# Batch norm's scale and shift made inside the dense stages that use them

### Which function is being tuned?

```python
def _batchnorm(h, gamma, beta):
    mu = h.mean(axis=0)
    var = h.var(axis=0)
    return gamma * (h - mu) * jax.lax.rsqrt(var + EPS) + beta
h = jax.nn.relu(x @ W_in + b_in)
for l in range(LAYERS):
    h_res = h
    h = _transformer_conv(h, src, tgt, edge_attr, Wq[l], ...)
    h = jax.nn.relu(_batchnorm(h, bn_gamma[l], bn_beta[l]))
    h = h + h_res
# then x = x + h, a layer norm, and a second network of dense layers
```

### What was edited?

The phase `batch_norm_params` is gone. Its VectorE steps, now `batch_norm_scale`, stand at the head of VectorE's list in the second and last dense stages, and its one GpSimd step at the head of GpSimd's list. ScalarE's list begins with a wait for the sixteenth VectorE step. SyncE's list, which issues the loads, is as it was. The steps themselves are the same.

```diff
-def batch_norm_params(nc, w, l):
-    with phase(nc, f"bn{l}") as ph, nc.Block() as block:
-        done, pool_done = ph.count("dve_done"), ph.count("pool_done")
-        agg = ph.sb("agg", [128, 3, 2])
-        sq = ph.sb("sq", [128, 3])
-        tmp = ph.sb("tmp", [128, 8])
-        rs = ph.sb("rs", [128, 4])
-        ratio = EDGES / NODES
-        @block.vector
-        def _(dve):
-            n = 0
-            def after(ins):
-                nonlocal n
-                n += 1
-                ins.then_inc(done, 1)
-                dve.wait_ge(done, n)
-            after(dve.bn_aggr(agg[:, 0], w.ystats[:]))
...
-            after(dve.tensor_scalar(rs[:, 0:1], tmp[:, 5:6], 0.0, EPS, ALU.max, ALU.add))
-            dve.wait_ge(pool_done, 1)
-            after(dve.tensor_tensor(w.bn[:, 0:1], w.gamma[:, l:l + 1], rs[:, 1:2], ALU.mult))
-            after(dve.tensor_scalar(w.bn_neg[:], w.bn[:, 0:1], -1.0, None, ALU.mult))
-            after(dve.tensor_tensor(tmp[:, 6:7], tmp[:, 1:2], w.bn[:, 0:1], ALU.mult))
-            after(dve.tensor_tensor(w.bn[:, 1:2], w.beta[:, l:l + 1], tmp[:, 6:7], ALU.subtract))
-        @block.gpsimd
-        def _(pool):
-            pool.wait_ge(done, 12)
-            pool.tensor_tensor(rs[:, 1:2], rs[:, 0:1], w.power[:, 0:1], ALU.pow).then_inc(pool_done, 1)
+def batch_norm_space(ph):
+    return Group(agg=ph.sb("bn_agg", [128, 3, 2]), sq=ph.sb("bn_sq", [128, 3]), tmp=ph.sb("bn_tmp", [128, 8]), rs=ph.sb("bn_rs", [128, 4]),
+                 step=ph.count("bn_step"), powered=ph.count("bn_powered"))
+BN_STEPS, BN_BEFORE_POWER = 16, 12
+def batch_norm_scale(dve, w, l, b):
+    n = 0
+    ratio = EDGES / NODES
+    agg, sq, tmp, rs = b.agg, b.sq, b.tmp, b.rs
+    def after(ins):
+        nonlocal n
+        n += 1
+        ins.then_inc(b.step, 1)
+        dve.wait_ge(b.step, n)
+    after(dve.bn_aggr(agg[:, 0], w.ystats[:]))
+    after(dve.bn_aggr(agg[:, 1], w.wends[:]))
+    after(dve.bn_aggr(agg[:, 2], w.ends[:]))
+    after(dve.tensor_tensor(sq[:], agg[:, :, 0], agg[:, :, 0], ALU.mult))
+    after(dve.tensor_tensor(sq[:], sq[:], agg[:, :, 1], ALU.add))
+    after(dve.tensor_tensor(tmp[:, 0:1], agg[:, 1, 0:1], agg[:, 2, 0:1], ALU.subtract))
+    after(dve.scalar_tensor_tensor(out=tmp[:, 1:2], in0=tmp[:, 0:1], scalar=ratio, in1=agg[:, 0, 0:1], op0=ALU.mult, op1=ALU.add))
+    after(dve.tensor_tensor(tmp[:, 2:3], sq[:, 2:3], sq[:, 1:2], ALU.subtract))
+    after(dve.scalar_tensor_tensor(out=tmp[:, 3:4], in0=tmp[:, 2:3], scalar=ratio, in1=sq[:, 0:1], op0=ALU.mult, op1=ALU.add))
+    after(dve.tensor_tensor(tmp[:, 4:5], tmp[:, 1:2], tmp[:, 1:2], ALU.mult))
+    after(dve.tensor_tensor(tmp[:, 5:6], tmp[:, 3:4], tmp[:, 4:5], ALU.subtract))
+    after(dve.tensor_scalar(rs[:, 0:1], tmp[:, 5:6], 0.0, EPS, ALU.max, ALU.add))
+    dve.wait_ge(b.powered, 1)
+    after(dve.tensor_tensor(w.bn[:, 0:1], w.gamma[:, l:l + 1], rs[:, 1:2], ALU.mult))
+    after(dve.tensor_scalar(w.bn_neg[:], w.bn[:, 0:1], -1.0, None, ALU.mult))
+    after(dve.tensor_tensor(tmp[:, 6:7], tmp[:, 1:2], w.bn[:, 0:1], ALU.mult))
+    after(dve.tensor_tensor(w.bn[:, 1:2], w.beta[:, l:l + 1], tmp[:, 6:7], ALU.subtract))
+def batch_norm_power(pool, w, b):
+    pool.wait_ge(b.step, BN_BEFORE_POWER)
+    pool.tensor_tensor(b.rs[:, 1:2], b.rs[:, 0:1], w.power[:, 0:1], ALU.pow).then_inc(b.powered, 1)
 def dense_second(nc, a, w, scratch, edge):
@@ -720,6 +722,7 @@
                     stage(c, c % 2, c // 2)
             return step
+        b = batch_norm_space(ph)
         with nc.Block() as block:
             @block.sync
             def _(sp):
@@ -763,6 +766,8 @@
             @block.scalar
             def _(act):
+                act.wait_ge(b.step, BN_STEPS)
                 def bn(k, q, r):
                     act.wait_ge(y_loaded[q // 2], 16 * r + 16)
                     act.activation(yin[:, q], yin[:, q], ACT.Relu, bias=w.bn[:, 1:2], scale=w.bn[:, 0:1]).then_inc(m.bn, 1)
@@ -797,6 +802,8 @@
             @block.gpsimd
             def _(pool):
+                batch_norm_power(pool, w, b)
                 def look_up(k, q, r):
                     pool.wait_ge(m.si, made(k))
                     pool.wait_ge(m.row, made(k - U))
@@ -808,6 +815,8 @@
             @block.vector
             def _(dve):
+                batch_norm_scale(dve, w, 0, b)
                 def take_index(k, q, r):
                     dve.wait_ge(m.row, made(k - U))
                     dve.tensor_copy(si[:, q], src[:, k:k + 1]).then_inc(m.si, 1)
@@ -1024,6 +1038,8 @@
             @block.vector
             def _(dve):
+                batch_norm_scale(dve, w, 1, b)
                 def make_x1(k, q, r):
                     dve.wait_ge(m.turned, made(k))
                     dve.wait_ge(m.xh, made(k))
@@ -1770,10 +1786,8 @@
                 prepare(nc, a, w, scratch, early)
                 first_layer_in(nc, a, w, scratch, early, edge)
             attention(nc, a, w, scratch, 0, edge)
-            batch_norm_params(nc, w, 0)
             dense_second(nc, a, w, scratch, edge)
             attention(nc, a, w, scratch, 1, edge)
-        batch_norm_params(nc, w, 1)
         dense_last(nc, a, w, scratch, out)
         edge_last(nc, a, w, scratch, out)
```

### What does the profiler show before the change?

One profiled execution on the slowest core, in us unless ns is written; L12 is line 12 of the kernel. 1 busy time (PEld: TensorE's weight loads), 2 busy tenths in 40 slices (PEclk: granted clock), 3 DMA queues, 4 the chain that ended last, 5 costly groups with the idle time before them and its releaser, 6 DMA issues. The chain is left out here.

```text
span 2407.3 us, 34024 instructions
## 1 busy us (share of the span) xinstructions
PE 1952.0 (81%) x7514; PEld 1100.2 (46%) x7514; DVE 1746.1 (73%) x5028; ACT 1346.8 (56%) x2609; POOL 1294.9 (54%) x1119
## 2 busy tenths in 40 slices
PE   0788888898698599998467795599899998599887
PEld 0344444443233344444233232377677776255554
DVE  2899999976799699998233897477777774455553
ACT  0889988882222477776122121477677764465552
POOL 4655555506860333332786000677777773688875
PEclk9999999999899799999678898699999999799999
DMA  4777777754221799998443132999999994444441
GB/s 142 207 234 228 232 225 226 230 170 113 47 50 33 250 362 369 376 370 316 122 119 96 50 95 62 268 300 313 310 307 312 316 300 143 125 116 123 111 123 25
DMA packets 289524, 476.42 MB, mean 198 GB/s; under 512 B 85787, under 2 KB 162472, under 8 KB 289199
## 3 DMA queue, kind: packets, MB, share of 16 engines
q1 hardware_dynamic: 239100, 441.09, 58.0%
q0 software_dynamic: 46400, 33.03, 6.6%
q10 hardware_dynamic: 3824, 0.13, 0.1%
HBM read 272.11 MB, written 202.60 MB: 197 GB/s over the span
## 5 line engine op out<-in xcount | busy, mean ns | idle before, releaser
L489 POOL DMA_INDIRECT first_x<-in_x,first_index x200 | 254.5, 1273 | 224.1 <-ACT first_xn L348 134.1
L348 ACT ACTIVATE first_xn<-first_x,first_nb,first_rstd 125x128 f32<-125x128 f32 x600 | 245.6, 486 | 63.5 <-DVE first_nb L538 63.5
L804 POOL DMA_INDIRECT second_entry<-node_map,second_si x100 | 128.7, 1287 | 206.4 <-DVE second_src_row L817 167.8
L1091 PE MATMUL last_psH<-last_g,W2a 128*128 128x500 f32 x400 | 193.8, 608 | 30.3 <-DVE last_hid L1053 30.3
L1100 PE MATMUL last_psO<-W2b,last_hid 128*125 128x128 f32 x1600 | 192.2, 274 | 0.0
L1100 PEld LDWEIGHTS last_psO<-W2b,last_hid 128*125 128x125 f32 x1600 | 184.1, 189 | 0.9 <-issue 0.9
L1134 POOL DMA_INDIRECT elast_x<-x_rows,elast_si x100 | 139.4, 1394 | 76.4 <-issue 62.1
L348 ACT ACTIVATE last_xn<-last_x,last_nb,last_rstd 125x128 f32<-125x128 f32 x400 | 164.0, 487 | 0.1
L1009 POOL TENSOR_TENSOR last_xh<-last_xin,last_hin 125x512 f32<-125x512 f32 x100 | 133.0, 1331 | 47.1 <-DMA last_xin<-in_x 46.7
L592 PE MATMUL first_psW<-first_h,W_in 128*128 128x500 f32 x300 | 155.6, 601 | 0.0
L329 DVE BATCH_NORM_STATS2 first_st<-first_x 125x6 f32<-125x128 f32 x600 | 129.6, 279 | 30.0 <-DMA first_x<-in_x 17.5
(11 more groups left out here) (266 smaller groups left out, 5171.0 us busy)
## 6 DMA issues: line engine op xcount, KB each, us to landing
hT<-first_h SPq DMA_DIRECT2D x100, 250.0 KB, 2.7
yT<-first_y SPq DMA_DIRECT2D x100, 250.0 KB, 2.4
second_yin<-yT SPq DMA_DIRECT2D x50, 500.0 KB
second_hin<-hT SPq DMA_DIRECT2D x50, 500.0 KB
yT<-second_y SPq DMA_DIRECT2D x50, 500.0 KB
last_yin<-yT SPq DMA_DIRECT2D x50, 500.0 KB
first_x<-in_x SPq DMA_DIRECT2D x100, 224.0 KB
h_rows<-second_rows SPq DMA_DIRECT2D x50, 448.0 KB
```

The costliest lines, as they stand in the source:

```text
L348: last = act.activation(xn[:, j], x[:, j], ACT.Relu, bias=nb[:, j:j + 1], scale=rstd[:, j:j + 1])
L489: pool.indirect_dma_start(x[:, to % X, j], None, a["x"], bass.IndirectOffsetOnAxis(index[:, end, r % 2, j:j + 1], 0), bounds_check=NODES - ...
L804: pool.indirect_dma_start(entry[:, q], None, scratch.node_map, bass.IndirectOffsetOnAxis(si[:, q], 0), bounds_check=NODES - 1, oob_is_err= ...
L1091: last = pe.matmul(psH[h][:, 0:CH], w.W2a[:, 0, h * 128:(h + 1) * 128], g[:, q % 2], start=True, stop=True)
```

### What were the times without the change?

| | |
|---|---|
| time, median of 3 runs | 2405.98 us (2405.55 to 2411.67) |
| profiled execution | 2409.03 us |
| its span in the trace | 2407.3 us |
| mean granted TensorE clock | 0.932 of full speed |
| PE busy | 1952.0 us (81%) |
| VectorE (DVE) busy | 1746.1 us (73%) |
| ScalarE (ACT) busy | 1346.8 us (56%) |
| GpSimd (POOL) busy | 1294.9 us (54%) |
| DMA traffic | 476.42 MB, mean 198 GB/s |

### Did it help?

The edit saved 0.76% of the run time.

| | before | after |
|---|---|---|
| median of 20 runs each | 2407.12 us | 2388.66 us |
| lowest and highest | 2396.61, 2421.2 | 2377.66, 2404.08 |
| ratio, 95% interval | | 0.9924 [0.9907, 0.994] |
| span of the profiled execution | 2407.3 us | 2385.0 us |

What follows compares the result with a forecast made beforehand. Both dense stages were taken as held by the DMA engines. Gains of 7.3 to 9.5 us per seam sum to 15 to 19, about 17: 2406.0 - 17 = 2389 us, range 2381 to 2397, with 0.92 for faster.

Steps and rivals of the forecast that it cites:

- The sum at the heads: Heads of both dense stages: ScalarE can start near 790.3 instead of 797.58 us, 7.3 us earlier, and 7.6 us at the second.
- The loads were said to start some 9 us earlier: Heads of both dense stages: loads start some 9 us earlier, no longer waiting for the chain, with buffers for four pairs of chunks.
- 7.3 to 9.5 us per place: Each of the two dense stages keeps its earlier start, as DMA engines work through most of the chain: 7.3 to 9.5 us gained.
- the forecast's lower figure: Second dense stage: the gain could be held to 7.3 us, the low end of 7.3 to 9.5 us.
- VectorE as the possible brake: First of the two changed dense stages: VectorE, 96% busy, could hold the gain to the lower figure, 7.3 us.
- The DMA engines did work through at the head: Both dense stages are held by the DMA engines (share 1.02 and 1.04), which should work through most of the chain.
- The way to no gain, 2405 us: Dense stages: their pace changes and the head start is eaten, ending at about 2405 us; chances 0.07 same, 0.01 slower.
- Chain steps stretched by the work beside them: Dense stage heads: the chain's small steps are stretched beside running transfers; part of the way to about 2405 us.
- Index look-ups starting behind the chain: Dense stages: index look-ups start only behind the chain, eating the head start; part of the way to about 2405 us.
- A poorer clock: Start of the dense stages: the clock is granted more poorly, eating the head start; part of the way to about 2405 us.

### Why was the prediction right, and where its terms were off?

- **The main cause.** The loads of the two dense stages now run while the batch norm's scale and shift are made, where before no transfer ran in that time: the DMA share of those ten microseconds went from 0.00 to 0.67 and 0.69. Together with the phase's barriers this took 18.3 us off 2407.1 (ratio 0.9924 [0.9907, 0.994]), and the forecast was 2389 us against 2388.66 measured. That the two times agree to less than 1 us is in part luck: the forecast took 17 us off 2406.0, and the measured gain has an interval of 14.4 to 22.4 us. With the loads held behind the chain and everything else as changed, only 5.3 us were gained (ratio 0.9978 [0.9956, 1.0]). So about 13 us are overlap and about 5 the removed phases, each give or take some 5 or 6 us.
- **The sum at the heads.** The forecast put ScalarE's first step 7.3 and 7.6 us earlier, from the chain's length of 7.86 us and the load's way of 3.6 us. The trace has 15.3 against 7.9 and 15.6 against 7.9 us behind the chain's start, so 7.4 and 7.7 us. The loads were said to start some 9 us earlier: they came 9.3 and 9.1 us earlier.
- **Which of the two counts.** The forecast gave 7.3 to 9.5 us per place, between the earlier compute step and the earlier transfers (which by its own rows are 9.3 us earlier, not 9.5). For the last stage the runs agree: changed alone it gained 8.4 us (3.9 to 13.0), and 8.7 us (4.1 to 13.5) with the chain made twice, where the first compute step started 3 us later than before the change. So there the gain doesn't hang on an earlier compute step but on the head start of the transfers, and a chain of twice the length cost nothing that could be measured; a cost of up to some 6 us can't be excluded.
- **The term that was too high.** For the second stage the forecast's lower figure was 7.3 us, with VectorE as the possible brake. From the chain's start to the last statistics step the trace has 6.3 us (356.22 before, 349.96 after) and, with this stage alone changed, 6.6 us (349.6); three traces that keep its phase as it was lie between 355.4 and 356.4 us. The DMA engines did work through at the head, as forecast: 120 us behind the chain's start they had moved 3.7 MB more than before, about 10 us at 365 GB/s. By 240 us this lead had shrunk to 2.3 MB, and it was 2.4 MB at 320 us, which is 6.6 us. So the dip of the DMA share at the head is not where the rest went. That it was lost in the middle of the stage is likely but not shown, as kernels with the same second stage differ by up to 0.9 MB in such counts, and whether VectorE was the brake no run shows. Timed against the kernel before, the second stage changed alone gave 11.1 us (6.3 to 15.7), which is too wide to correct the 6.6 us of the trace. The two places add up: 11.1 + 8.4 = 19.5 us against 18.3.
- **The limit of the overlap.** With the chain twice the second stage took 355.2 us and paid 5.2 us for 8.2 us of later compute: the fourth pair of loads was issued 6.4 us behind the chain's start and the fifth, which needs a free buffer, only 18.4 us behind it, with a DMA share of 0.68 in between. So the transfers do matter there, but the buffers for them are full before a chain of that length ends.
- **The way to no gain, 2405 us.** It had three parts. Chain steps stretched by the work beside them: not in the changed kernel, where each small step took 0.16 us as before. Index look-ups starting behind the chain: they start 9.2 us behind the chain's start instead of 14.9, since they too had waited for the phase. A poorer clock: before and after, TensorE is granted 0.50 of its full speed, the level of 1.2 GHz, in the first ten microseconds of both heads, after having stood idle, and in the middle of the stages 1.00 and 0.98 before, 1.00 and 1.00 after. At the head of the second stage it rose sooner, as TensorE began to work sooner: 0.75 and 1.00 in the second and third ten microseconds, against 0.50 and 0.84.
- **What stays open.** How the 18.3 us divide between the two places, and between overlap and removed phases, to better than some 5 us. The code ahead of the first chain is the same in all eight kernels traced, and yet that chain started anywhere between 782.3 and 794.0 us; the attention stage varied from 347.6 to 352.8 us without a cause in the kernels. From its chain to the first load behind it the last stage took 551.5 us in the trace before and 540.1 us in the changed kernel, more than the timed gain of 8.4 us. It took 542.9 us with the loads held behind the chain, and 550.3 us with its phase kept and the chain doubled, which by its length should have been 559. So single traces of this stage differ by up to 9 us for a reason that no run shows, and what is said of it above rests on the timed runs.

The Trainium skill, in "DMA: Bandwidth & Descriptors" under "Rules for kernel authors", advises issuing a DMA early, computing, and waiting on its semaphore late, so that the fixed cost is overlapped. This case agrees, and shows that more than the fixed cost can be had: before the change it was 4.1 us from the issue of the last stage's first load to its first use, but 7.3 us worth of transfers are ahead now.

### What carries over to other kernels?

A short serial chain between two stages costs its whole length if it has a phase of its own (8.9 us per 7.9 us of chain here), and less if the next stage's loads are issued ahead of it: about 4 us for a second chain of 7.9 us, with an interval from nearly 0 to nearly 8. How much of it hides went with the buffers in these two stages: bytes that fit ahead of the first compute step, divided by the rate, must cover the wait for that step. With the chain made twice, 6 MB at 250 GB/s (24 us) covered 18.6 us in the last stage, and 4 MB at 370 GB/s (11 us) did not cover 16.1 us in the second. To find whether a stage keeps a head start, lengthen the chain on purpose and see whether the time moves.

### What did the runs show of the hardware?

With the chain twice in the last stage, GpSimd's adds on freshly loaded data ran beside the end of the second pass. Timeline of that kernel:

```profile
1503.53 0.16 DVE L678 TENSOR_TENSOR bn<-gamma,last_bn_rs 128x1 f32<-128x1 f32 x1 [0.78 <-POOL last_bn_rs L687]
...
1511.23 4.92 POOL L1030 TENSOR_TENSOR last_xh<-last_xin,last_hin 125x512 f32<-125x512 f32 x4
1511.38 1.13 DVE L678 TENSOR_TENSOR bn<-gamma,last_bn_rs 128x1 f32<-128x1 f32 x1 [0.74 <-POOL last_bn_rs L687]
...
1512.55 0.15 DVE L679 TENSOR_SCALAR bn_neg<-bn 128x1 f32<-128x1 f32 x1
1512.73 1.00 DVE L680 TENSOR_TENSOR last_bn_tmp<-last_bn_tmp,bn 128x1 f32<-128x1 f32 x1
...
1513.77 1.18 DVE L681 TENSOR_TENSOR bn<-beta,last_bn_tmp 128x1 f32<-128x1 f32 x1
```

VectorE steps on one column with two tensors as inputs took 1.00 to 1.18 us instead of 0.16, and the one with a single tensor, between them, 0.15 as ever. Each two-input step ended just behind a GpSimd add: the four adds take 4.92 / 4 = 1.23 us each, so the first three end at 1512.46, 1513.69 and 1514.92 us, and the three steps at 1512.51, 1513.73 and 1514.95. The chain ended 2.8 us later than two chains of 7.86 us would. The Trainium skill, in "GPSIMD Engine Reference" under "Specifications", says that GpSimd's SBUF interfaces are shared with VectorE, with contention for VectorE instructions with two SBUF inputs; the trace agrees, with 1.00 to 1.18 us against 0.16 for the same steps without an add beside them. In the changed kernel this didn't happen, by 3.8 us: the chain ended at 1489.40 and the first add, waiting for its data, started at 1493.18.
